# Diagonal masks of windowed attention: added in PSUM by VectorE instead of by products on TensorE

### What does this kernel compute?

```python
# x: (8, 2048, 2048); 16 heads of 128; window C = 512, four chunks
def window_attention(q, k, v):            # per head
    # chunk n of queries sees the keys of chunks n-1 and n
    scores = q_chunk @ k_two_chunks.T / sqrt(128)
    band = (j >= i) & (j <= i + C)        # i in 0..511, j in 0..1023
    scores = where(band & (key exists), scores, -big)
    return softmax(scores) @ v_two_chunks
x = x + layernorm(attention(layernorm(x) @ w_qkv.T) @ w_out.T)
h = layernorm(x)                          # feed-forward, hidden 5632, 8-bit weights
x = x + layernorm((silu(gate(h)) * up(h)) @ down)
```

### What was edited?

The scores' mask products and their wait for the mask tile go. VectorE adds the mask to the ends of the tile in PSUM, waits for its own addition on a semaphore, and then takes the maximum. There is one addition per tile: over 2 x 128 columns, in the first chunk over 128.

```diff
@@ dve_heads
                     e.wait_ge(sc_mm, i + 1)
                     n = P * (t + 1 if c == 0 else 5)
+                    sc = ps0[:, (t % 2) * 1024:(t % 2) * 1024 + 1024]
+
+                    if c == 0:
+                        tick(e.tensor_tensor(sc[:, n - P:n], sc[:, n - P:n], MK[:, P:2 * P], ALU.add))
+                    else:
+                        ends = sc.rearrange("p (a c) -> p a c", c=512)[:, :, 0:P]
+                        tick(e.tensor_tensor(ends, ends, MK[:].rearrange("p (a c) -> p a c", c=P),
+                                             ALU.add))
+                    e.wait_ge(dvc, nd)
                     e.reduce_max(nb[i % 16], ps0[:, (t % 2) * 1024:(t % 2) * 1024 + n],
                                  axis=AX.X, negate=True).then_inc(mx_rdy, 1)
@@ pe_scores
             if c == 0 and t == 0:
-                e.wait_ge(const_rdy, 3)
                 e.wait_ge(un_ev, UN[("qk", h, 1, 3)])
             if i >= 2:
                 e.wait_ge(ex_done, i - 1)
             if c == 0:
                 n = (t + 1) * P
-                e.matmul(ps0[:, lo:lo + n], q, kk[:, 0:n], start=True, stop=False)
-                e.matmul(ps0[:, lo + n - P:lo + n], IDB[:], MK[:, P:2 * P],
-                         start=False, stop=True).then_inc(sc_mm, 1)
+                e.matmul(ps0[:, lo:lo + n], q, kk[:, 0:n], start=True, stop=True
+                         ).then_inc(sc_mm, 1)
                 return
             k0 = (c - 1) * C + t * P
-            e.matmul(ps0[:, lo:lo + 512], q, kk[:, k0:k0 + 512], start=True, stop=False)
+            e.matmul(ps0[:, lo:lo + 512], q, kk[:, k0:k0 + 512], start=True, stop=True)
             e.matmul(ps0[:, lo + 512:lo + 640], q, kk[:, k0 + 512:k0 + 640],
-                     start=True, stop=False)
-            e.matmul(ps0[:, lo:lo + P], IDB[:], MK[:, 0:P], start=False, stop=True)
-            e.matmul(ps0[:, lo + 512:lo + 640], IDB[:], MK[:, P:2 * P],
-                     start=False, stop=True).then_inc(sc_mm, 1)
+                     start=True, stop=True).then_inc(sc_mm, 1)
```

### What did one profiled run look like?

How to read it: one execution, slowest core, us unless ns; L and a number is a source line. 1 busy time by engine, 2 the same in 40 slices (tenths; PEclk the granted TensorE clock), 3 DMA queues, 4 the chain that set the end, 5 groups by cost and what they waited for, 6 DMA issues and landing times.

```text
span 3107.3 us, 39345 instructions; the slowest of 8 cores (3074.1 to 3107.3 us)
## 1 busy us (share of the span) xinstructions
PE 3001.5 (97%) x15520; PEld 1431.6 (46%) x15520; DVE 1018.0 (33%) x1624; ACT 642.6 (21%) x1099; POOL 119.8 (4%) x172
## 2 busy tenths in 40 slices
PE   4999999999988999999999999999999999999997
PEld 2445555555544444444444444444444444444443
DVE  5434444454456566311211220221111111123333
ACT  2333333333334131100000000000001110032111
POOL 0000000000000000000000000000000000000000
PEclk9889999999999999999999999999999999999998
DMA  8431132132155542201111110110121152245654
GB/s 257 125 87 55 47 92 63 38 99 57 38 173 162 177 153 115 69 14 48 48 39 30 45 44 21 48 48 24 38 75 48 52 174 102 102 155 211 212 210 152
DMA packets 170627, 291.14 MB, mean 94 GB/s; under 512 B 7632, under 2 KB 130000, under 8 KB 156112
## 3 DMA queue, kind: packets, MB, share of 16 engines
q1 hardware_dynamic: 152016, 215.74, 22.0%
q0 software_dynamic: 18432, 72.89, 7.4%
HBM read 215.72 MB, written 72.88 MB: 93 GB/s over the span
## 4 chain that ended last, share of the span: by engine, by line
PE 95%; DMA 2%; DVE 2%; issue 1%; ACT 1%; SPq 0%; DVEq 0%; ACTq 0%; POOL 0%; POOLq 0%
PE ps L1057 39%; PE ps L1109 20%; PE ps L949 15%; PE ps L957 7%; PE ps L1043 7%; PE ps L1000 2%; PE ps L1011 2%; PE ps L981 1%; ACT PR L824 1%; DMA XS<-x 1%; PE ps L1024 0%; PE ps L933 0%; DMA CF<-wqkvT 0%; DVE STT L600 0%; DMA V<-x 0%
## 5 line engine op out<-in xcount | busy, mean ns | idle before, releaser
L1057 PE MATMUL ps<-AT,BB 128*128 128x512 bf16 x5376 | 1161.0, 379 | 0.0
L1057 PEld LDWEIGHTS ps<-AT,BB 128*128 128x128 bf16 x5376 | 526.0, 98 | 634.3
L949 PE MATMUL ps<-AT,WQK 128*128 128x512 bf16 x2048 | 475.9, 387 | 0.0
L1109 PE MATMUL ps<-BB,AT 128*128 128x512 bf16 x2048 | 449.8, 380 | 7.4 <-DMA AT<-zTs 7.4
L684 DVE SCALAR_TENSOR_TENSOR SM<-ps,STT,SM 128x2048 bf16<-128x2048 f32 x44 | 103.4, 2351 | 926.6 <-PE ps L1057 926.6
L1109 PEld LDWEIGHTS ps<-BB,AT 128*128 128x128 bf16 x2048 | 201.0, 98 | 251.1 <-issue 11.1
L866 ACT ACTIVATE SM<-ps,STT 128x2048 bf16<-128x2048 f32 x44 | 86.6, 1967 | 1094.6 <-PE ps L1057 1094.6
L949 PEld LDWEIGHTS ps<-AT,WQK 128*128 128x128 bf16 x2048 | 198.5, 99 | 226.0 <-issue 39.5
L957 PE MATMUL ps<-WV,AT 128*128 128x512 bf16 x1024 | 245.2, 395 | 0.4 <-ACT AT L779 0.4
L600 DVE TENSOR_REDUCE STT<-ps 128x1 f32<-128x640 f32 (+4 forms) x256 | 178.2, 736 | 154.8 <-PE ps L985 91.9
L1043 PE MATMUL ps<-BB,AT 128*128 128x512 bf16 x1024 | 223.5, 379 | 1.0 <-ACT AT L811 1.0
(11 more groups left out here) (87 smaller groups left out, 1643.3 us busy)
## 6 DMA issues: line engine op xcount, KB each, us to landing
CF<-wqkvT SPq DMA_DIRECT2D x48, 1024.0 KB, 11.8
AT<-zTs SPq DMA_DIRECT2D x31, 1408.0 KB, 9.2
zTs<-SM POOLq DMA_DIRECT2D x44, 512.0 KB, 4.8
CF<-woutT SPq DMA_DIRECT2D x16, 1024.0 KB, 7.4
CF<-x SPq DMA_DIRECT2D x16, 1024.0 KB, 6.6
x1s<-CF POOLq DMA_DIRECT2D x16, 1024.0 KB, 4.1
CF<-x1s SPq DMA_DIRECT2D x16, 1024.0 KB, 6.9
out<-CF POOLq DMA_DIRECT2D x32, 512.0 KB, 4.3
```

What stands on the lines that cost most here:

```text
L949: ins = e.matmul(o, w[:, k * P:(k + 1) * P], h1T(k, q * 512, 512), start=(k == 0), stop=(k == NKE - 1))
L1057: return e.matmul((ps1 if up else ps0)[:, n * 512:(n + 1) * 512], w[:, lo:lo + P], h1T(k, n * 512, 512), start=(k == 0), stop=(k == NKE - 1))
L1109: ins = e.matmul(ps0[:, (st % 2) * 1024 + n * 512:(st % 2) * 1024 + (n + 1) * 512], AT[:, lo:lo + P], wd_ap(kt)[:, n * 512:(n + 1) * 512], ...
```

### How long did it take before?

| | |
|---|---|
| median of 3 runs | 3110.67 us (3083.14 to 3584.15) |
| profiled execution: time / span of its slowest core | 3108.85 / 3107.3 us |
| PE (TensorE) busy | 3001.5 us, 97% |
| DVE (VectorE) busy | 1018.0 us, 33% |
| ACT (ScalarE) busy | 642.6 us, 21% |
| chain that ended last | PE 95%, DMA 2%, DVE 2%, ACT 1% |

### What was predicted before the run?

TensorE was taken to set the pace almost everywhere in the heads stage. Products removed (24.6 us) and additions' delays (25 us) summed to nil; the forecast was 3106 us, between 3080 and 3128, with 0.92 for within 2%.

### Faster or slower?

Run time went up by 0.75%.

The changed kernel takes 3129.24 us (median; 3110.72 before): 1.0075 times the time of before, with a 95% interval of 1.0044 to 1.0106.

The account below looks back on a forecast made before the run.

Parts of the forecast that it names:

- products off, heads 0 to 11: Heads 0 to 11: mask products leaving TensorE, at about 55 ns each, were to save 18.5 us.
- products off, heads 12 to 15: Heads 12 to 15: mask products leaving TensorE, at about 55 ns each, were to save 6 us.
- additions, heads 0 to 11: Heads 0 to 11: VectorE's additions hidden behind projection units, but 4 us lost where weight casts stand ahead of a maximum.
- additions, heads 12 to 15: waits: Last four heads: 12 times 1.0 us ahead of second pairs in heads 12 to 14, some 9 us in head 15.
- sum: Whole kernel: 24.6 us taken off TensorE's path against 25 us given back by VectorE's additions, so nil.
- 448 times 0.055 is 24.6 us off the path: Heads stage: 448 mask products of 128 columns, about 55 ns each, leave TensorE's path, if the rest holds.
- 12 single microseconds in heads 12 to 14: Slot ahead of the second pair, without a projection unit: the second exponential comes about 1.0 us later, 12 times.
- 9 in the last head: Head 15, without any projection unit: all 16 additions show, costing some 9 us.
- The feared other side: Heads 0 to 11: every chunk VectorE-bound after its casts, losing 1.5 us 48 times, 3180 us; slower by over 2% 0.05.

### Why was the prediction wrong?

**The outcome and its cause.** The change made the kernel slower: 3129.24 us after 3110.72, 1.0075 times by the ratio of the runs (1.0044 to 1.0106). On core 0 of the traces, from which the lengths below are taken, the heads lost 18.8 us. The cause is VectorE's addition on the path from a score to the free score buffer in the last four heads, where TensorE has too few projections to fill the time. These heads went from 182.8 to 207.4 us; with the mask products put back on TensorE in these four heads alone they took 182.5 us again (core 2), and with no mask anywhere 181.9 us. The addition there costs 207.4 less 181.9, or 25.5 us.

**The measured sum.** The kernel without any mask prices the removal of the products, and its difference to the changed kernel prices the additions. A third kernel, the changed one with 119 products of no use in TensorE's waits of heads 12 to 15, kept the clock up there (197.0 us) and divides the last loss into waits and clock. That division is rough: the clock of the four heads was 0.98 in that kernel and 0.95 in the one without mask, and the useless products may cost something themselves. Lengths in us:

| | forecast | measured |
|---|---|---|
| products off, heads 0 to 11 | -18.5 | 652.3 - 662.8 = -10.5 |
| products off, heads 12 to 15 | -6 | 181.9 - 182.8 = -0.9 |
| additions, heads 0 to 11 | +4 | 657.0 - 652.3 = +4.7 |
| additions, heads 12 to 15: waits | +21 | 25.5 - 10.4 = +15.1 |
| additions, heads 12 to 15: clock | none | 207.4 - 197.0 = +10.4 |
| sum | nil | +18.8 us |

**The step that failed first: "448 times 0.055 is 24.6 us off the path".** The prediction counted the time of all 448 mask products as time saved. Their price was about right: without any mask TensorE's busy time in heads 0 to 11 fell by 17.7 us on core 4, whose trace has all products, against 18.5 forecast. That all of it lay on the path was wrong, since only 10.5 us came back as time, and 11.4 us in all 16 heads. The rest stood in the shade of another wait. Behind the first two scores of a chunk TensorE turns to the product with V, which needs VectorE's copy of the tiles just transposed. TensorE alone on the timeline (start, duration, instruction) of a chunk before the change:

```profile
232.66 0.38 PE L981 MATMUL ps<-QK 128*128 128x512 bf16 x1
...
233.60 1.25 PE L1011 MATMUL ps<-PT,V 128*128 128x512 bf16 x8
...
238.14 0.38 PE L981 MATMUL ps<-QK 128*128 128x512 bf16 x1
...
238.91 3.62 PE L957 MATMUL ps<-WV,AT 128*128 128x512 bf16 x16
```

The same chunk after:

```profile
231.27 0.38 PE L988 MATMUL ps<-QK 128*128 128x512 bf16 x1
...
232.22 1.25 PE L1015 MATMUL ps<-PT,V 128*128 128x512 bf16 x8 [0.24 <-DVE PT L631]
...
236.76 0.38 PE L988 MATMUL ps<-QK 128*128 128x512 bf16 x1
...
237.30 3.62 PE L966 MATMUL ps<-WV,AT 128*128 128x512 bf16 x16
```

The first pair reaches the product with V after 0.94 us before and 0.95 us after, four mask products or none: they were replaced by a wait of 0.24 us. The second pair, with a projection behind it, falls from 0.77 to 0.54 us, the four products' 0.22 us. TensorE's wait for this copy in heads 1 to 11 of core 0, before, after, and without any mask, shows the sum of it, some 8 us more. It grows without any addition too, so it comes from the products that are gone:

```profile
PE ps L1011 <- DVE PT L622: 6.1, 12, 0.5
```

```profile
PE ps L1015 <- DVE PT L631: 14.4, 32, 0.8
```

```profile
PE ps L1006 <- DVE PT L622: 14.0, 32, 0.8
```

In heads 12 to 15 only 0.9 us came back without any mask. TensorE's waits for the score buffer (21.8 to 23.3 us) and for this copy (2.3 to 4.3 us) grew there, and the granted clock was 0.95 instead of 0.97.

**The term that was missing: the clock.** The forecast counted VectorE's delay as waiting alone. In the last four heads of the changed kernel TensorE waits longer, and its granted clock stands at half, the level of 1.2 GHz, for 47.7 us instead of the 10.2 us of before, so that its products there run slower. Transposes on the timeline of the changed kernel, the first at full clock in head 13, the other in head 15, where the clock stood at 0.50:

```profile
887.52 1.06 PE L1004 MATMUL ps<-IDB,PR 128*128 128x128 bf16 x16
```

```profile
982.25 0.58 PE L988 MATMUL ps<-QK 128*128 128x512 bf16 x1 [4.49 <-ACT PR L833]
...
984.06 1.86 PE L1004 MATMUL ps<-IDB,PR 128*128 128x128 bf16 x16
```

The same sixteen transposes take 1.06 and 1.86 us. With the 119 useless products in the waits the granted clock of the four heads rose from 0.88 to 0.98 and they took 197.0 instead of 207.4 us: some 10.4 us are the clock's. The Trainium skill, "TensorE: Matmul & The Clock Gate", section "Terms", puts the penalty at the gated time times one less the clock ratio. By that rule the step from 0.88 over 207.4 us to 0.98 over 197.0 us would be worth about 21 us, an estimate from that page and the granted clocks of the two stretches; the measured 10.4 us is about half. Part of the difference is that TensorE is busy for only 34.6 of the 47.7 us at half clock; the rest stays open. The forecast had no such term, though the clock of 0.97 from 960 to 1020 us stood in a row of the trace before.

**What was right, and what was only off in size.** That VectorE would need some 0.42 us for an addition and 1.35 us for a score, more than ScalarE, held: the addition took 425 ns and the maximum 825 ns, and two additions on the timeline follow each other by 1.27 us (from 867.92 to 869.19 us). Where the delay would show held as well: hidden behind projections, bare in heads 12 to 15, and once more where weight casts stand ahead of a maximum (4 us forecast, 4.7 measured, 3.6 of them in heads 4 and 8). The price of the bare waits was set at 21 us, 12 single microseconds in heads 12 to 14 and 9 in the last head; it came out at 15.1, as 7.2 and 7.9. Two errors, some 13 us of gain that wasn't there and 10 us of clock, stand against this one of 6 us. The forecast of 3106 us missed by 23: 18.5 us between the two medians, and 4.7 us by which it lay under the time of before, for which its sum, nil, gives no reason. The range, which ended at 3128, missed by one. The feared other side, VectorE-bound chunks throughout at 3180 us, didn't come: heads 0 to 11 gained 5.8 us.

### What carries over to other kernels?

Before work is counted as taken off the busiest engine's path, look at what that engine does next: if its next instruction waits for another engine, the removed work turns into that wait, as two fifths of it did here in heads 0 to 11 (10.5 of 17.7 us came back). Split the sum by stages in which the critical engine has filler and those in which it has none; here one change gained 5.8 us in the first and lost 24.6 us in the second, and the mixed kernel, with the masks on VectorE only in heads 0 to 11, kept the gain without the loss in its stretches (656.7 and 182.5 us), though its whole time, 0.9974 of before (0.9915 to 1.0034), can't be told from it. A wait of TensorE may be dearer than its length, because the clock can fall with it.

### What did the runs show of the hardware that was not expected?

Useless work made a stretch shorter: with 119 products of no use the last four heads of the changed kernel fell from 207.4 to 197.0 us, with a granted clock of 0.98 instead of 0.88.

The halved clock didn't need one long wait. In the changed kernel it stood at 0.50 from 855.0 to 861.8 us. The timeline of TensorE there has a wait of 0.72 us, then products, then a wait of 1.72 us, in which the clock falls:

```profile
852.20 0.40 PE L984 MATMUL ps<-QK 128*128 128x128 bf16 x2 [0.72 <-ACT QK L810]
852.67 1.25 PE L1015 MATMUL ps<-PT,V 128*128 128x512 bf16 x8
855.64 0.48 PE L984 MATMUL ps<-QK 128*128 128x384 bf16 x1 [1.72 <-ACT PR L833]
```

```profile
855.00:861.80 6.80, 5.63 (x13) 2.08 (x15) 3.54 (x11) 2.95 (x9) 0.54 (x1) 0.50 0.79 309
```

Nor did the longest wait cause the fall that goes with it. The wait of 4.49 us in head 15 ends at 982.25 us, and so begins at about 977.8 us, where the clock falls. In the 6.8 us ahead TensorE was busy for 3.42 us, with waits of 0.78, 1.41 and 0.83 us between short products:

```profile
971.00:977.80 6.80, 3.42 (x26) 1.63 (x24) 6.38 (x15) 3.84 (x9) 0.54 (x1) 1.00 1.01 326
977.80:991.40 13.60, 7.24 (x37) 3.94 (x38) 12.42 (x24) 5.27 (x12) 0.00 (x0) 0.50 1.00 316
```
